# Two unread products per slot in the lead-in of a fused terrain-flow convolution kernel

## The edit

In each slot that has no main tile yet, TensorE multiplies 512 columns of `WA` by the first 128 columns of `WA`, twice, into the PSUM bank `PP[0]`, whose content nobody reads. These products stand after `hp` and ahead of `second_layers`. They wait for no semaphore and raise none. There are 77 such slots, so 154 products. Nothing else is changed.

```diff
@@ -1122,6 +1122,11 @@
                 nc.tensor.matmul(acc[:], WC[:, 1], XH[:, o + 2:o + 4, 2:2 + W], start=False,
                                  stop=True).then_inc(sums_made, 1)
 
+            def keep_warm():
+
+                for _ in range(2):
+                    nc.tensor.matmul(PP[0][:], WA[:, 0], WA[:, 0:4].rearrange("p t m -> p (t m)"), start=True, stop=True)
+
             hp(("mean", 0))
             pe.wait_ge(fused_lo, 1)
 
@@ -1135,6 +1140,8 @@
                 m = S.tile_at(s)
                 if m is not None:
                     main(m)
+                elif s < MAIN_AT:
+                    keep_warm()
                 if s in S.group:
                     second_layers(s)
```

## The computation

```python
xg = x.mean(axis=1, keepdims=True)                       # mean over channels
gx, gy = conv(xg, sobel_x, pad=1), conv(xg, sobel_y, pad=1)
slope = jnp.sqrt(gx * gx + gy * gy + 1e-06)
terrain = tile([xg, slope, gx / (slope + 1e-06), gy / (slope + 1e-06)], 64)
h = lrelu(bn_eval(conv(terrain, tfp_w1, tfp_b1)))        # 1x1, 64 channels
flow_pref_logits = conv(h, tfp_w2, tfp_b2)               # 1x1, 8 channels
cur = flow_pref_logits
for _ in range(3):
    w = jax.nn.softmax(cur, axis=1)
    u = jnp.concatenate([w, flow_pref_logits], axis=1)
    d = lrelu(bn_eval(conv(u, fuc_w1, fuc_b1, pad=1)))   # 3x3, 32 channels
    cur = cur + conv(d, fuc_w2, fuc_b2)                  # 1x1, 8 channels
final_fw = jax.nn.softmax(cur, axis=1)
convergence = jax.nn.sigmoid(calculate_inflow(final_fw)) # sum over 8 shifted neighbours
entropy = -jnp.sum(final_fw * jnp.log(final_fw + 1e-08), axis=1, keepdims=True) / math.log(8.0)
gully, ridge = jnp.split(conv(x, carver_w, carver_b, pad=1), 2, axis=1)   # 3x3, 128 channels
combined = jnp.concatenate([x, convergence * gully, entropy * ridge], axis=1)
return x + conv(combined, fusion_w, fusion_b)            # 1x1, 64 channels
```

## Baseline

| | |
|---|---|
| time, median of 3 runs | 3213.15 us (3211.87 to 3215.07) |
| profiled execution, own time | 3215.98 us |
| its span in the trace | 3214.2 us |
| its mean granted TensorE clock | 0.987 of full speed |
| TensorE busy | 2977.8 us (93%), 13504 products and transposes |
| ScalarE busy | 2327.0 us (72%) |
| VectorE busy | 2266.7 us (71%) |
| GpSimd busy | 2218.5 us (69%) |

### Profiler output for the unedited kernel

One profiled execution on the slowest core, in us unless ns is written; L12 is line 12 of the kernel. 1 busy time (PEld: TensorE's weight loads), 2 busy tenths in 40 slices (PEclk: granted clock), 3 DMA queues, 4 the chain that ended last, 5 costly groups with the idle time before them and its releaser, 6 DMA issues.

```text
span 3214.2 us, 46536 instructions
## 1 busy us (share of the span) xinstructions
PE 2977.8 (93%) x13504; PEld 2041.3 (64%) x13504; DVE 2266.7 (71%) x3933; ACT 2327.0 (72%) x3951; POOL 2218.5 (69%) x3264
## 2 busy tenths in 40 slices
PE   0566999999999999999999999999999999999998
PEld 0223666666666666666666666666666666666667
DVE  4124677777777777777777777777777777777776
ACT  0346777777877778777877877787778777877664
POOL 3545778777777777777787777877775666656664
PEclk9979999999999999999999999999999999999999
DMA  5312555555555555555555555555554545454565
GB/s 151 88 56 68 131 137 129 128 132 131 141 118 138 127 132 141 121 138 131 137 127 122 140 136 124 130 136 137 129 113 108 111 110 111 111 121 105 117 133 114
DMA packets 282444, 394.34 MB, mean 123 GB/s; under 512 B 32417, under 2 KB 257297, under 8 KB 257521
## 3 DMA queue, kind: packets, MB, share of 16 engines
q1 hardware_dynamic: 280800, 388.82, 51.9%
q10 hardware_dynamic: 1392, 2.55, 0.3%
HBM read 278.84 MB, written 69.21 MB: 108 GB/s over the span
## 4 chain that ended last, share of the span: by engine, by line
PE 67%; ACT 12%; POOL 8%; issue 6%; DVE 3%; DMA 2%; SPq 2%; ACTq 0%; POOLq 0%; DVEq 0%
PE PP L1118 25%; PE CP L1054 11%; PE PP L1120 8%; PE TP L1100 5%; PE HP L1068 4%; PE PX L1112 3%; PE PP L1122 3%; PE PP L1121 3%; POOL XL L651 2%; ACT XS L767 2%; ACT XL L763 2%; PE HP L1064 2%; PE OP L1084 2%; ACT SZ L774 1%; ACT HD L708 1%
## 5 line engine op out<-in xcount | busy, mean ns | idle before, releaser
L1118 PE MATMUL PP<-XL,WA 128*128 128x512 f32 x4608 | 1165.4, 397 | 0.0
L1118 PEld LDWEIGHTS PP<-XL,WA 128*128 128x128 f32 x4608 | 874.0, 190 | 197.2 <-issue 1.0
L651 POOL TENSOR_TENSOR XL<-XO,XH 64x774 fp32r<-64x774 f32 x384 | 710.6, 1850 | 30.8
L623 POOL TENSOR_TENSOR E<-E,MX 128x256 f32<-128x256 f32 x256 | 162.3, 634 | 720.7 <-DVE MX L909 719.8
L1054 PE MATMUL CP<-WT,K 128*128 128x512 f32 x1024 | 565.9, 635 | 43.1 <-ACT LC L796 28.8
L896 DVE SCALAR_TENSOR_TENSOR T<-PP,cbias,CB 128x512 f32<-128x512 f32 x512 | 380.6, 743 | 273.9 <-PE PP L1122 273.1
L955 DVE TENSOR_TENSOR XO<-PX,SZ 64x512 f32<-64x512 f32 x512 | 350.2, 684 | 263.5 <-ACT SZ L774 257.6
L774 ACT ACTIVATE SZ<-PX 64x512 f32<-64x512 f32 x512 | 304.7, 595 | 296.4 <-DVE PX L899 289.6
L1120 PE MATMUL PP<-XH,WB 128*128 128x512 f32 x1536 | 442.9, 396 | 0.0
L899 DVE SCALAR_TENSOR_TENSOR PX<-PX,VEC,T 128x512 f32<-128x512 f32 x512 | 388.5, 759 | 18.1
L780 ACT ACTIVATE WT<-TP 128x512 f32<-128x512 f32 x512 | 306.3, 598 | 74.6 <-PE TP L1100 63.2
(11 more groups left out here) (148 smaller groups left out, 4415.2 us busy)
## 6 DMA issues: line engine op xcount, KB each, us to landing
CB<-ce_maps SPq DMA_DIRECT2D x256, 512.0 KB, 6.6
XO<-in_x SPq DMA_DIRECT2D x120, 576.0 KB, 5.8
out<-XO SPq DMA_DIRECT2D x128, 512.0 KB, 4.4
XC<-in_x SPq DMA_DIRECT2D x112, 512.0 KB, 4.0
HW<-E SPq DMA_DIRECT2D x512, 56.0 KB, 1.9
HW<-E SPq DMA_DIRECT2D x512, 7.5 KB, 2.0
HL<-LE SPq DMA_DIRECT2D x128, 56.0 KB, 1.9
LC<-in_x SPq DMA_DIRECT2D x5, 1024.0 KB, 15.4
```

What stands on the lines that cost most here:

```text
L651: nc.gpsimd.tensor_tensor(XL[0:C, lines], XF[:, lines], XH[0:C, lines].bitcast(f32), ALU.subtract).then_inc(lo_made, 1)
L1118: nc.tensor.matmul(acc[:], WA[:, tap], XL[:, o + dr:o + dr + 2, dc:dc + W], start=(tap == 0), stop=False)
```

## A guess before measuring

The lead-in was taken as bound by short steps between engines and the exchange of rows, then TensorE as the bound; 7 us plus 3 us of warmer clock, less 2 us of pairs, gave 8 us: 3205 us, range 3194 to 3218 us.

## On the chip

The kernel needs nearly the same time, 0.28% less.

The changed kernel took 3204.40 us, median of nine runs (3195.51 to 3206.54), beside 3212.00 us for the kernel before in the same comparison (3209.21 to 3215.07). The ratio is 0.9972, 95% interval 0.9963 to 0.9980: faster by 0.28%. The prediction was 3205 us.

The account below looks back on a forecast made before the run.

Parts of the forecast that it names:

- A warm block of eight slots is worth 1.5 us: Lead-in, 126 to 275 us: 33.4 us a block colder, 31.9 us warm; about 4.5 blocks, 7 us gained.
- The dip of the clock just ahead of the first main tile: Between 312 and 329 us: half clock costs about 3 us on the chain, three or four steps at 1 us.
- The pairs would cost 2 us on the path: Lead-in: added products that delay a convolution or a second layer cost 2 us; most fall into TensorE's waits.
- The other side, 3228 us: Lead-in: clock stays at half, 1 us in perhaps 15 of 77 slots lies on the path; slower 0.15.
- The mechanism: Lead-in: added products warm TensorE's clock, shortening its steps; the gain passes to the end, 8 us; faster 0.52.

## Looking back

### Why the prediction was right, and where its steps were off

The forecast was 3205 us, 8 us faster, because two extra products a slot would hold up TensorE's clock in the lead-in, the first 330 us, which has no main tiles. The kernel took 3204.4 us against 3212.0 us, and 3201.9 us against 3213.9 us in a second comparison.

**The main cause is the clock.** The extra products do no useful work; they raise the share of the lead-in that TensorE spends at 2.4 GHz instead of 1.2 GHz, and TensorE's steps there lie on the path. With the products cut from 512 to 32 columns, in the same places, the kernel took 3218.5 us against 3213.9 us for the kernel before, ratio 1.0011 (1.0001 to 1.0021), and the clock of slots 16 to 31 was 0.51 to 0.55, against 0.77 to 0.89 with 512 columns. So the order of the instructions gives nothing; the columns do. Over slots 16 to 47 the clock was 0.74 without the products (124.5 us), 0.88 with them in both traces (117.1 and 118.7 us) and 0.65 with 32 columns (133.3 us). The lead-in from the first features to the first main tile took 248.8 and 244.6 us without the products and 232.3 and 236.1 us with them. Other executions agree: in the second comparison the median clock over a whole execution was 0.988 with the products (8 executions), 0.982 without (30) and 0.981 with 32 columns (12).

The path shows it step by step. The chain of waits of the kernel before (start us, us, what), where the first small convolutions run:

```profile
126.29 1.10 PE TP L1100 x4
...
128.06 2.07 PE CP L1054 x2
130.14 0.87 PE TP L1100 x4
...
133.11 2.04 PE CP L1054 x2
...
136.69 2.07 PE CP L1054 x2
...
140.67 1.94 PE HP L1068 x4
...
143.36 0.69 PE OP L1084 x4
```

The same stretch of the chain after:

```profile
120.22 1.08 PE TP L1100 x4
121.31 0.85 PE PP L1128 x2
122.16 1.91 PE CP L1054 x2
124.07 0.87 PE TP L1100 x4
...
127.04 1.10 PE CP L1054 x2
...
129.26 1.13 PE CP L1054 x2
...
132.10 1.07 PE HP L1068 x4
...
133.92 0.47 PE OP L1084 x4
```

The pair (L1128) stands in the chain here with 0.85 us, at half clock; it is a cost. From the second convolution on the clock is up: 1.10 us instead of 2.04 us, 1.13 us instead of 2.07 us, and 1.07 us instead of 1.94 us for the second layers. From the first transposes (L1100) to the first of the small transposes back (L1084) it is 13.7 us instead of 17.1 us.

The Trainium skill, "TensorE: Matmul & The Clock Gate", section "Part 1: The HAM clock gate (the "warmup" mystery)", says that "the default state is throttled, and activity releases the throttle". The traces agree: 2.04 us and 1.10 us for the same convolution, and a block of eight slots at 0.51 of the clock with 32 columns, 0.77 with 512.

**A warm block of eight slots is worth 1.5 us, 7 us in all from 126 to 275 us: right in direction, too small.** The two traces of the kernel before took 131.2 and 124.5 us for slots 16 to 47 (four blocks of eight), the two with the change 117.1 and 118.7 us. By the means that is 127.8 - 117.9 = 9.9 us, 2.5 us a block; with slots 48 to 55, in which the forecast's stretch ends, it is 9.2 us. The price of 1.5 us came from comparing a colder stretch with a warmer one that had other work in it, and it hangs on the marker. By the features on GpSimd, which the forecast took, the two stretches were 33.4 and 31.9 us a block; by the transposes of the same features on TensorE, in the same trace, they are 33.7 and 28.0 us, 5.7 us apart.

**The dip of the clock just ahead of the first main tile would cost 3 us less: this missed.** The last stretch before the first main tile took 24.60 us and 24.61 us without the pairs, 24.60 us and 24.67 us with them. The clock was 0.72 there before and 0.86 in the second trace with the pairs (from the last feature transposes to the first main tile; columns: us, busy us of TensorE's products and weight loads, VectorE, ScalarE and GpSimd, clock, DMA share, GB/s), and the stretch was no shorter:

```profile
309.71:334.32 24.61, 15.46 (x53) 7.38 (x52) 10.83 (x25) 17.58 (x31) 19.82 (x30) 0.72 0.52 132
```

```profile
291.26:315.93 24.67, 15.78 (x64) 8.01 (x63) 11.00 (x25) 17.61 (x31) 19.89 (x30) 0.86 0.55 132
```

The forecast took three or four half-clock steps from TensorE's timeline to be on the path. The chain of waits of the kernel before has two of them between 312 and 329 us:

```profile
319.36 1.10 PE TP L1100 x4
...
322.38 1.97 PE HP L1068 x8
```

At the full clock the same steps take 0.64 and 1.06 us elsewhere in that trace, so an estimated 1.4 us was to be had on this chain, not 3 us. The rest of it there is mostly the work of GpSimd and ScalarE, among it the inputs of the first main tile. TensorE's clock still falls there with the pairs, too. A window of the changed kernel (columns as above), and TensorE's timeline ahead of it and in it (start us, us, and in brackets the idle time before, with what ended it):

```profile
300.00:310.00 10.00, 7.91 (x27) 4.11 (x28) 2.43 (x7) 7.21 (x12) 5.46 (x9) 0.66 0.58 149
```

```profile
291.65 1.10 PE L1054 MATMUL CP<-WT,K 128*128 128x512 f32 x2 [1.66 <-ACT LC L796]
...
298.46 0.63 PE L1100 MATMUL TP<-ID,LW 128*128 128x128 f32 x4 [1.55 <-POOL LW L590]
...
301.01 1.93 PE L1068 MATMUL HP<-D,K 128*32 128x512 f32 x8 [1.26 <-ACT D L801]
302.88 2.08 PE L1054 MATMUL CP<-WT,K 128*128 128x512 f32 x2
```

TensorE waits 1.66, 1.55 and 1.26 us for ScalarE and GpSimd here, in spite of a pair in each slot, and the steps at 301.01 and 302.88 us run at half clock. Two products a slot are not enough to hold the clock through this stretch; whether more would be was not tried.

**The pairs would cost 2 us on the path: about that in slots 16 to 31, more in one trace.** The chain of waits of the changed kernel holds a pair twice in slots 16 to 31, with 1.7 us in all, in both traces. In the first trace it holds 3.5 us more in slots 0 to 7, where the block got shorter all the same (11.41 us against 12.05 us); in the second it runs through GpSimd and DMA there, and has no pair. Where the clock is up anyway, a pair is not to be seen: the block of slots 48 to 55 took 29.28 us with pairs and 29.37 us at full clock without them. With products of 32 columns, which do not raise the clock, the lead-in took 252.0 us, against 248.8 and 244.6 us without pairs; with one trace, and 4.2 us between those two, it stays open whether the instructions themselves cost anything.

**The other side, 3228 us, with the clock at half in spite of the pairs,** did not come: the clock was 1.00 in slots 32 to 39.

**The mechanism held; that 3205 us came out within 1 us is in part luck.** By the means of the two traces each, the lead-in from the first features on was 12.5 us shorter: 1.3 us in slots 0 to 15, where the forecast counted nothing, 9.9 us in slots 16 to 47, 1.4 us in slots 48 to 63 and nothing in the last stretch. The forecast had 7 + 3 - 2 = 8 us. So one term was too small, another too large, and the medians differ by 7.6 us in one comparison and 12.0 us in the other.

**Where the pairs count.** With the pairs in slots 8 to 39 alone the kernel took 3211.0 us (ratio 0.9988), with them in the other slots alone 3212.2 us (0.9991), and with them in slots 8 to 47 it took 3205.7 us (0.9979, 0.9969 to 0.9988). The step between the first and the last is one block: when the pairs stop at slot 39, the next eight slots run at a clock of 0.70 and take 41.66 us; with pairs they run at 0.86 and take 36.01 us. So it is not enough to warm the engine once; it falls back at the next stretch of waits. Why these slots then took longer than without any pairs (37.71 us at 0.73 and 34.94 us at 0.80) is not shown. Pairs in slots 8 to 47 are about as good as all of them: the lead-in took 235.6 us, and the median clock over a whole execution was 0.988, against 0.981 for the kernel before in the same comparison. Whether what two stretches of pairs gain can be added is not settled: by the lead-ins (242.7 and 244.5 us, against a mean of 246.7 us without pairs) slots 8 to 39 alone gain 4.0 us and the other slots 2.2 us, together half of the 12.5 us, but single traces of one kernel differ by 4 us.

**What stays open.** The part of the measured difference that is the lead-in's is known from few traces: 8.6 and 16.6 us, in two pairs of traces of the two kernels. The medians differ by 7.6 and 12.0 us. Two things beside the lead-in move single executions: the transposes of the mean, ahead of every pair, came between 62.6 and 69.1 us in eight traces, and the last 64 tiles took 278.9 to 284.3 us. The second bears on the three times under "Where the pairs count" and on that with 32 columns: in the traces of these four kernels the last 64 tiles took 282.2 to 284.3 us, 3 to 5 us more than in the four traces of the kernels before and after, which agree within 0.2 us. If all their executions have it, their lead-ins gained that much more than their times say.

### What to carry to other kernels

Where a stretch is bound by a round of short steps between engines, TensorE may be half idle and yet on the path, at half its clock. Compare the duration of one and the same small product in that stretch and in a busy one (here 2.04 us and 1.10 us): if it doubles, unread products in TensorE's waits can pay, if they have enough columns (here 512 did and 32 did not) and go on through the stretches in which the clock would fall again (here as far as slot 47; as far as slot 39 was too short). Price them by the same block of work at either clock, not by two different blocks, and look at each stretch by itself: where the waits stay long in spite of them, the clock falls all the same, and where other engines hold the path, a warmer clock may gain nothing (here 24.61 us at 0.72 and 24.67 us at 0.86).

### What the runs showed of the hardware that was not expected

- A clock of 1.00 in the windows does not prove full speed. In the trace of the kernel before a window reads 1.00 while the convolutions in it take 2.04 and 2.07 us:

```profile
130.00:140.00 10.00, 6.81 (x15) 3.13 (x13) 1.50 (x2) 3.82 (x7) 4.69 (x7) 1.00 0.43 120
```

The Trainium skill, "TensorE: Matmul & The Clock Gate", section "Seeing it yourself", warns "Don't fully trust per-event HAM data"; these are the records of the clock gate. This trace agrees; the duration of a known product decides.

- The end of the kernel, too, can lose the clock. The last 64 tiles (from the start of tile 448 to that of tile 511) took 278.9 to 279.1 us in the four traces of before and after, and 284.3, 283.0, 283.6 and 282.2 us in those of the four kernels with altered pairs, though the pairs end some 2,600 us earlier. Eight tiles of this stretch with the pairs of 32 columns, and the same eight in the second trace of the changed kernel:

```profile
3047.34:3086.38 39.04, 35.03 (x142) 25.56 (x143) 27.31 (x43) 22.40 (x35) 25.05 (x29) 0.96 0.62 133
```

```profile
3027.94:3063.32 35.38, 33.47 (x142) 24.41 (x143) 25.22 (x43) 22.40 (x35) 25.30 (x29) 1.00 0.69 146
```

  A clock of 0.96 goes with 3.7 us more; whether the clock is all of it is not shown. The two traces of each of the kernels before and after agree within 0.1 us, which speaks for a property of the program; with one trace of each other kernel it stays open.
